# Eight dense FFN tiles ahead of the expert blocks, the router logits of all sequences in front, and eight weight pieces whose low halves are formed by accumulating DMA

### Which function is being tuned?

```python
xn = layernorm(x)                                   # x: (4, 512, 256)
h = rmsnorm(xn) * pre_norm_w
a = sigmoid(h @ w_a + decay_bias)
signal = sqrt(clip(1 - a * a, 1e-8)) * (sigmoid(h @ w_i) * (h @ w_v))
rec = scan(a, signal)                               # state = a * state + signal, along the sequence
x1 = xn + rec @ out_proj_w
h2 = rmsnorm(x1) * ffn_norm_w
gate, up = split(h2 @ w_gate_up)                    # 2 * 1024 columns
dense = x1 + (silu(gate) * up) @ w_down
vals, idx = top_k(xn @ w_router, 2); p = softmax(vals)
moe = sum over the 2 experts e of a token: p_e * (relu(xn @ w_fc[e]) ** 2 @ w_proj[e])
out = x + dense + moe
```

### Which lines change?

The expert blocks run beside tiles 8 to 24 instead of 4 to 19, with 8 bare tiles ahead of them and 7 behind. Output projection and transpose of sequence 1 stand between bare tiles (after tiles 4 and 6), on two PSUM banks of their own. The logits of all four sequences are formed before the first output projection, with hT of the sequences in other places; the choice of experts on VectorE moves up with them. VectorE normalises sequences 2 and 3 instead of ScalarE. For weight pieces 3 to 10 (all of the dense FFN's, and two of w_fc's) ScalarE writes minus the high half into the place of the low half (a second copy of the piece with scale -1), and a DMA that GpSimd issues adds the piece from DRAM onto it; before, GpSimd subtracted pieces 3 to 8 and VectorE 9 and 10. The first two tiles use the same Silu as the others.

The diff, cut:

```diff
+        hT = [(put(f"hT{c}_hi", [P, K, S], F32R, at), put(f"hT{c}_lo", [P, K, S], F32R, at + 4 * KB))
+              for c, at in enumerate((Wpj_hi_at, h2T_at[0], Wpj_hi_at + 8 * KB, Wpj_hi_at))]
...
+        BY_DMA = range(3, 11)
+        w_whole = {n: sem(f"w_whole{n}") for n in BY_DMA}
...
-        FIRST = 4
-        LAST = 19
-
-        PROJECT = {5: 1, 9: 2, 15: 3}
-        TURN = {6: 1, 12: 2, 18: 3}
+        FIRST = 8
+        LAST = 24
+
+        PROJECT = {11: 2, 17: 3}
+        TURN = {13: 2, 20: 3}
+
+        SLOTS, PROJECT_1, TURN_1 = 3, 4, 6
+
+        def aside(b):
+
+            return 6 if b == 1 else 0
...
                     if b == 0:
                         pe.wait_ge(wo_loaded, 16)
                         pe.wait_ge(xhT_copied, B)
+                    elif b == 1:
+                        pe.wait_ge(routed, 1)
+                        pe.wait_ge(count_taken, 1)
                     else:
...
                     if b == 0 and m in (0, 4):
-                        pe.wait_ge(w_lo, FFN_FIRST if m == 0 else FFN_ALL)
+                        pe.wait_ge(w_whole[3 if m == 0 else 6], 16)
...
+                    if b == 0 and m in (0, 4):
+                        pe.wait_ge(w_whole[4 if m == 0 else 7], 16)
...
-            for n in range(4):
-                aiv(0, n)
+            aiv(0, 0)
+            aiv(0, 1)
             transpose_x(1)
+            aiv(0, 2)
+            aiv(0, 3)
+            logits(0)
             aiv(0, 4)
             aiv(0, 5)
-            logits(0)
+            transpose_x(2)
             aiv(1, 0)
+            logits(1)
             aiv(1, 1)
-            transpose_x(2)
-            for n in range(2, 4):
-                aiv(1, n)
-            logits(1)
-            for n in range(4, 6):
-                aiv(1, n)
             transpose_x(3)
             logits(2)
+            aiv(1, 2)
+            logits(3)
+            aiv(1, 3)
             output_projection(0, 0)
             output_projection(0, 1)
-            logits(3)
-            for n in range(4):
+            aiv(1, 4)
+            aiv(1, 5)
+            count()
+            for n in range(6):
                 aiv(2, n)
-            count()
             transpose_h2(0, 0)
             transpose_h2(0, 1)
-            aiv(2, 4)
-            aiv(2, 5)
-            for n in range(6):
+            for n in range(5):
                 aiv(3, n)
             for d in range(FIRST):
                 gate_up(d, 0)
                 gate_up(d, 1)
-                if d == 2:
+                if d == 1:
+                    aiv(3, 5)
+                if d == SLOTS:
                     slots()
                 if d:
                     down(d - 1)
+                if d == PROJECT_1:
+                    output_projection(1, 0)
+                    output_projection(1, 1)
+                if d == TURN_1:
+                    transpose_h2(1, 0)
+                    transpose_h2(1, 1)
...
-                        pe.wait_ge(we_lo, 4)
+                        for n in range(FFN_ALL, BY_DMA[-1] + 1):
+                            pe.wait_ge(w_whole[n], 16)
+                        pe.wait_ge(we_lo, FFN_ALL + 4 - BY_DMA[-1] - 1)
...
-                A.activation(pieces[n][1][0], pieces[n][1][2], ACT.Copy).then_inc(w_hi, 1)
+                hi, lo, raw = pieces[n][1]
+                A.activation(hi, raw, ACT.Copy).then_inc(w_hi, 1)
+                if n in BY_DMA:
+                    A.activation(lo, raw, ACT.Copy, scale=-1.0).then_inc(w_minus, 1)
...
-                A.activation(gu[d % 2][:, :], ps[:, gu_bank(d), :], ACT.Sigmoid if d < 2 else ACT.Silu).then_inc(sg_ready, 1)
+                A.activation(gu[d % 2][:, :], ps[:, gu_bank(d), :], ACT.Silu).then_inc(sg_ready, 1)
...
-            normalise_x(1)
             split_h(0)
             copy_xh(0)
+            normalise_x(1)
             store_xh(1)
             decay(0, 0)
             decay(0, 1)
-            normalise_x(2)
+            split_h(1)
+            copy_xh(1)
             input_gate(0, 0)
             input_gate(0, 1)
-            split_h(1)
+            store_xh(2)
             decay_squares(0)
+            split_h(2)
             gains(0)
-            copy_xh(1)
-            store_xh(2)
-            normalise_x(3)
+            copy_xh(2)
+            store_xh(3)
+            split_h(3)
+            copy_xh(3)
             decay(1, 0)
             decay(1, 1)
-            split_h(2)
-            copy_xh(2)
-            store_xh(3)
+            weights_hi(3)
             input_gate(1, 0)
             input_gate(1, 1)
-            split_h(3)
-            copy_xh(3)
-            weights_hi(3)
+            decay_squares(1)
+            gains(1)
             squares(0)
             weights_hi(4)
-            normalise(0)
             decay(2, 0)
             decay(2, 1)
-            weights_hi(5)
+            normalise(0)
             input_gate(2, 0)
             input_gate(2, 1)
             split_h2(0)
...
+            decay_squares(3)
             input_gate(3, 0)
             input_gate(3, 1)
-            weights_hi(7)
+            gains(2)
+            gains(3)
             gate(0)
-            decay_squares(3)
-            weights_hi(8)
+            weights_hi(6)
             split_gu(0)
             gate(1)
-            for b in range(1, B):
-                gains(b)
+            weights_hi(7)
             split_gu(1)
             gate(2)
-            weights_hi(9)
-            weights_hi(10)
+            weights_hi(8)
             split_gu(2)
             gate(3)
+            weights_hi(9)
+            split_gu(3)
+            gate(4)
+            weights_hi(10)
+            split_gu(4)
+            squares(1)
+            gate(5)
             weights_hi(11)
+            split_gu(5)
+            normalise(1)
             weights_hi(12)
-            split_gu(3)
-            for n in range(13, 16):
-                weights_hi(n)
+            gate(6)
+            split_gu(6)
+            weights_hi(13)
+            split_h2(1)
+            gate(7)
+            weights_hi(14)
+            split_gu(7)
+            weights_hi(15)
             weights_hi(ALL - 1)
...
+            def normalise_x(c):
+                dve.wait_ge(rstd_ready, c + 1)
+                for j in range(J):
+                    t = J * c + j
+                    last = V.tensor_scalar(X[c][:, j, :], X[c][:, j, :], mv[:, t, 0:1], rn1[:, t:t + 1],
+                                           ALU.subtract, ALU.mult)
+                last.then_inc(xh_ready[c], 1)
...
             statistics(3)
+            normalise_x(2)
             split_h(1)
+            normalise_x(3)
+            scales()
             gated_value(0, 0)
             gated_value(0, 1)
-            scales()
+            split_h(2)
             signal(0, 0)
             signal(0, 1)
             cumulate(0, 0)
             recur(0, 0)
-            split_h(2)
+            split_h(3)
             cumulate(0, 1)
             recur(0, 1)
-            split_h(3)
+            take_logits()
+            top_two()
             gated_value(1, 0)
             gated_value(1, 1)
+            take_counts()
             add_residual(0, 0)
             add_residual(0, 1)
-            take_logits()
-            top_two()
-            take_counts()
             place_tokens()
+            signal(1, 0)
+            signal(1, 1)
             split_h2(0)
             gated_value(2, 0)
             gated_value(2, 1)
             blocks(0)
             blocks(1)
             gated_value(3, 0)
-            gated_value(3, 1)
             lanes(0)
             token_weights()
-            gate(0)
-            up(0)
             lanes(1)
             lanes(2)
+            lanes(3)
+            up(0)
+            gated_value(3, 1)
             split_gu(0)
-            lanes(3)
-            gate(1)
             up(1)
+            cumulate(1, 0)
+            split_gu(1)
+            recur(1, 0)
+            up(2)
             experts()
-            split_gu(1)
+            split_gu(2)
+            cumulate(1, 1)
+            up(3)
             block_list()
-            weights_lo(9)
-            up(2)
-            weights_lo(10)
-            split_gu(2)
-            signal(1, 0)
-            signal(1, 1)
+            recur(1, 1)
+            split_gu(3)
+            up(4)
             signal(2, 0)
+            split_gu(4)
+            add_residual(1, 0)
+            add_residual(1, 1)
             signal(2, 1)
-            up(3)
+            signal(3, 0)
+            up(5)
+            signal(3, 1)
+            split_gu(5)
             weights_lo(11)
+            up(6)
             weights_lo(12)
-            signal(3, 0)
-            signal(3, 1)
+            split_gu(6)
+            split_h2(1)
             weights_lo(13)
+            up(7)
             weights_lo(14)
...
+            def weights_whole(n):
+                pool.wait_ge(w_minus, n - BY_DMA[0] + 1)
```

(77 more changed lines are left out.)

7 lines of the change are left out of this document (3 added, 4 removed).

### What does the profiler show before the change?

How to read it: one execution, slowest core, us unless ns; L and a number is a source line. 1 busy time by engine, 2 the same in 40 slices (tenths; PEclk the granted TensorE clock), 3 DMA queues, 4 the chain that set the end, 5 groups by cost and what they waited for, 6 DMA issues and landing times.

```text
span 333.8 us, 5643 instructions
## 1 busy us (share of the span) xinstructions
PE 295.5 (89%) x1842; PEld 260.8 (78%) x1842; DVE 200.8 (60%) x460; ACT 171.5 (51%) x361; POOL 156.3 (47%) x130
## 2 busy tenths in 40 slices
PE   6589979957685889799899998999999989999993
PEld 6568868746574778698799997889999778888882
DVE  2277747889998984368845555884565552343332
ACT  2669737726836333664336557443655752222220
POOL 5523121500860335748765866786586664316000
PEclk9779979979969899979999999999999999999999
DMA  6999910007030102433433444334443452919931
GB/s 218 355 385 372 422 62 0 0 2 196 0 111 17 34 16 51 65 50 51 66 64 65 65 66 66 64 63 67 67 64 66 64 62 34 165 26 156 226 124 64
DMA packets 31228, 34.29 MB, mean 103 GB/s; under 512 B 5088, under 2 KB 28896, under 8 KB 31168
## 3 DMA queue, kind: packets, MB, share of 16 engines
q0 software_dynamic: 11712, 14.58, 27.7%
q1 hardware_dynamic: 16560, 17.25, 15.2%
q10 hardware_dynamic: 2928, 2.10, 2.0%
HBM read 22.06 MB, written 13.96 MB: 108 GB/s over the span
## 4 chain that ended last, share of the span: by engine, by line
PE 72%; DVE 15%; ACT 4%; issue 3%; DMA 2%; POOL 2%; SPq 1%; DVEq 0%; ACTq 0%; POOLq 0%
PE ps L353 60%; PE ps L411 5%; PE ps L545 4%; DMA X<-in_L_attn_x_dram 2%; PE ps L379 2%; ACT h L704 1%; DVE at_lane L1018 1%; PE ps L424 1%; DVE hT_lo L887 1%; DVE gu L1064 1%; PE ps L362 1%; DVE one_of L1028 1%; DVE dec L921 1%; DVE nblk L984 1%; DVE h2T_lo L936 1%
## 5 line engine op out<-in xcount | busy, mean ns | idle before, releaser
L1281 POOL DMA_INDIRECT xg<-xh_dram,gather_u x39 | 49.5, 1270 | 55.4 <-DVE picks L1094 30.5
L1290 POOL DMA_INDIRECT acc_dram<-yb,gather_u x39 | 62.4, 1599 | 15.2 <-issue 8.6
L353 PE MATMUL ps<-h2T_lo,Wgu_hi 128*128 128x512 f32 x128 | 43.4, 400 | 0.0
L353 PE MATMUL ps<-Wd_hi,guT_hi 128*128 128x256 f32 x128 | 37.2, 291 | 6.8 <-DVE guT_lo L1069 6.8
L353 PE MATMUL ps<-h2T_hi,Wgu_hi 128*128 128x512 f32 x128 | 40.8, 400 | 0.7 <-DVE h2T_lo L936 0.7
L1064 DVE TENSOR_TENSOR gu<-gu,ps 128x512 f32<-128x512 f32 x32 | 21.9, 685 | 30.9 <-PE ps L353 30.8
L353 PE MATMUL ps<-h2T_hi,Wgu_lo 128*128 128x512 f32 x128 | 40.2, 396 | 0.0
L353 PE MATMUL ps<-Wd_hi,guT_lo 128*128 128x256 f32 x128 | 37.0, 289 | 0.0
L353 PE MATMUL ps<-Wd_lo,guT_hi 128*128 128x256 f32 x128 | 37.0, 289 | 0.0
L724 ACT ACTIVATE gu<-ps 128x512 f32<-128x512 f32 x32 | 19.1, 597 | 34.1 <-PE ps L353 34.0
L1111 DVE TENSOR_TENSOR aT_lo<-ps,aT_hi 128x256 fp32r<-128x256 f32 x39 | 16.5, 424 | 27.4 <-ACT aT_hi L754 25.1
(11 more groups left out here) (167 smaller groups left out, 691.6 us busy)
## 6 DMA issues: line engine op xcount, KB each, us to landing
X<-acc_dram POOLq DMA_DIRECT2D x8, 512.0 KB, 9.1
acc_dram<-zero SPq DMA_DIRECT2D x1, 2176.0 KB, 14.3
X<-in_L_attn_x_dram SPq DMA_DIRECT2D x4, 512.0 KB, 8.0
Wgu_raw<-in_L_attn_w_gate_up_dram SPq DMA_DIRECT2D x4, 512.0 KB, 9.8
xh_dram<-X ACTq DMA_DIRECT2D x4, 512.0 KB, 7.5
Wfc_raw<-in_L_ffn_w_fc_dram SPq DMA_DIRECT2D x4, 512.0 KB, 11.5
Wpj_raw<-in_L_ffn_w_proj_dram SPq DMA_DIRECT2D x4, 512.0 KB, 4.0
out_dram<-X SPq DMA_DIRECT2D x3, 512.0 KB, 6.1
```

The lines of the kernel that those rows point to most:

```text
L353: return nc.tensor.matmul(dst, lhs, rhs, start=start, stop=stop, skip_group_check=group)
L1281: pool.indirect_dma_start(out=xg[i % XG][:, :], out_offset=None, in_=xh_dram, in_offset=bass.IndirectOffsetOnAxis(ap=gather_u[:, i:i + 1], ...
L1290: pool.indirect_dma_start(out=acc_dram[i % 2], in_=yb[i % YB][:, :], in_offset=None, compute_op=ALU.add, out_offset=bass.IndirectOffsetOnA ...
```

### How long did it take before?

| what | before |
| --- | --- |
| time, median of 3 (lowest to highest) | 336.8 us (336.75 to 338.13) |
| time of the profiled execution | 335.52 us |
| its span | 333.8 us |
| TensorE busy | 295.5 us (89%) |
| VectorE busy | 200.8 us (60%) |
| ScalarE busy | 171.5 us (51%) |
| GpSimd busy | 156.3 us (47%) |
| TensorE share of the chain that ended last | 72% |
| VectorE share of that chain | 15% |

### Faster or slower?

The kernel now needs 5.8% less time.

The changed kernel took 318.4 us (median of 4 runs, 315.9 to 320.9), the kernel before 337.0 us beside it: 18.6 us less. The ratio is 0.9417 (95% interval 0.9339 to 0.9496), or 5.8% faster; it compares fast runs only, without the changed kernel's slowest (320.93 us). That slowest run is the profiled one, while the trace of the kernel before is of an execution of 335.52 us, so the two traces show only 14.6 us of the difference.

A forecast was written before the change was run, and what follows sets the result against it. TensorE was taken to bound the kernel except in front, where 9 to 12 of its 16 us idle would come back; less 0 to 3 us at the end, likeliest gain 10 us, 336.8 to 327 us (321 to 334).

The forecast's parts named there:

- VectorE holds the first tiles up; that is what can be won: Front, 60 to 100 us: VectorE busy 37.2 of 40 us, TensorE only 30.5; 9 to 12 us of idle time come back.
- the 16 us of idle time from 60 to 130 us: TensorE's idle time in front, busy 53.6 of 70 us; 9 to 12 of the 16 us were to come back.
- The products stay the same, so only this idle time can be won: TensorE's matmuls over the whole kernel: unchanged, so the gain can come only from its 16 us of idle time in front.
- the granted clock of 0.83: TensorE's granted clock falls to 0.83 in front, between 60 and 100 us; no gain was assigned to it.
- The DMA additions should land ahead of their tiles: Weight pieces formed by DMA, with ScalarE's second copies, arrive in time; late pieces for tiles 0 and 4 were the feared case.
- VectorE keeps most of its list: VectorE up to the first block: loses two low halves and two gate products, gains two normalisations, stays nearly full.
- Four more bare tiles add TensorE work that VectorE can run beside: Behind the choice of experts: four bare tiles at 4.2 us each add 17 us of TensorE work.
- The end, 0 to 3 us of cost: Behind the last block: eight additions take 26 us, ending about 33 us after it; 0 to 3 us off the gain.

### Why was the prediction wrong in size?

Forecast was a gain of 10 us, to 327 us (321 to 334). Measured was 318.4 us, a gain of 18.6 us. The direction was right, the time lay below the range.

The main cause of the gain: before, VectorE set the pace up to the first expert block. From 60 us to the first expert product it was busy 43.6 of 46.4 us and TensorE 33.0. The change puts 21.6 us of TensorE's work (four tiles, a projection, a transpose) into that front part, at the price of only 5.1 us more of VectorE's. From the start of the span to the first expert product (all in us):

| kernel | TensorE work moved ahead | VectorE busy | product starts at | VectorE idle |
| --- | --- | --- | --- | --- |
| before | 0 | 76.3 | 106.4 | 30.1 |
| before, dense pieces' low halves by DMA | 0 | 68.6 | 98.1 | 29.5 |
| before, two more bare tiles | 8.5 | 85.6 | 117.7 | 32.1 |
| changed | 21.6 | 81.4 | 118.6 | 37.1 |
| changed, late choice | 21.6 | 81.9 | 112.2 | 30.3 |
| changed, GpSimd subtracts again | 21.6 | 91.8 | 115.3 | 23.5 |
| changed, GpSimd subtracts again, late choice | 21.6 | 91.2 | 122.0 | 30.7 |

In the kernel before and its two variants VectorE's idle time is nearly the same, so the sum of its work places the product. In the changed kernel that no longer holds: with 91.8 and 91.2 us of VectorE's work the product starts at 115.3 and at 122.0 us, with 81.4 and 81.9 us at 118.6 and at 112.2. Behind the product, the changed kernel and its variants take 200.3 to 201.4 us, against 205.8 before without the moved work, so the order of tiles and blocks also wins some 5 us there. With DMA halves and early choice both taken back, the kernel took 323.2 us (ratio 0.9652), 12.5 us of the gain.

- **"VectorE holds the first tiles up; that is what can be won": right.** TensorE's idle time fell from 38.3 to 29.3 us, by 9.0 us; of the 16 us of idle time from 60 to 130 us, 7.8 came back in the profiled run, where 9 to 12 were forecast.
- **"The products stay the same, so only this idle time can be won": the step that failed.** The same 1842 matmuls were busy 295.5 us before and 289.9 us after. Before, TensorE went back to work at a lowered granted clock behind waits of 3.5, 4.2 and 4.0 us (0.66, then 0.56 and 0.76, then 0.77 in stretches of 5 us, that is between the levels of 1.2 and 2.4 GHz), and this time counts as busy. The prediction quoted the granted clock of 0.83 and never priced it. Filling these three idle stretches of the kernel before with matmuls that nobody reads, with no wait shortened, took 3.8 us off (332.2 us). In the two traces 5.6 us of the 14.6 are matmuls done in less time, and this term was missing from the sum.
- **"The DMA additions should land ahead of their tiles": true, but the wrong question; the second term put at nothing.** They were priced only by the work they take off VectorE directly. In the kernel before they are worth 8.8 us alone (327.2 us), because GpSimd's subtractions had stretched five small VectorE operations from 1.6 to 10.5 us.
- **The prices do not add.** In the changed kernel, giving pieces 3 to 8 back to GpSimd cost nothing (316.0 us), and moving the choice of experts back cost nothing (315.9 us); both together, with two halves more on VectorE, cost about 7 us (323.2 against 316 us). The subtractions stretch VectorE's operations with the choice early as well as late (by 7.7 and 7.8 us in all). Only with subtractions and a late choice does the stretching fall ahead of a product that TensorE waits for: 3.5 us in the kernel before and 4.1 us with both taken back, at most 0.3 us with either one in place. That this wait, with the lowered clock behind it, is the whole of the 7 us is not shown.
- **"VectorE keeps most of its list": two errors that partly cancelled.** The forecast left out that the recurrence of sequence 1, 7.1 us, came ahead of the blocks, and that the stretching went away. The order taken without DMA halves and early choice gained 12.5 us, near the 10 forecast; the rest is what the forecast had at nothing. This split and the one into idle and busy time are two views of the same gain and do not add.
- **"Four more bare tiles add TensorE work that VectorE can run beside": right as a sum, wrong as a rule for each tile.** Two more bare tiles in the kernel before, with sequence 1's recurrence moved ahead of the blocks, gave 333.9 us against 335.6: they brought VectorE 10 us and TensorE 8.5. Repacking VectorE's list there gave 333.3 us. What the change adds beyond that is two further tiles and sequence 1's projection and transpose ahead of the first block.
- **The end, 0 to 3 us of cost: right, in its working too.** The eight additions took 26 us from the first issue to the last landing and ended 33 us after the last block, both as estimated, and the last Silu to the end of the span took 11.0 us instead of 10.2.

The traces give 14.6 us of the 18.6, since the changed kernel was traced in its slowest run. What stays open: how the 12.5 us divide between the two further bare tiles, sequence 1's projection and transpose out of the blocks, and the smaller parts of the change (the normalisations on VectorE, the Silu of the first two tiles). They weren't tried apart: with eight bare tiles the next tile already belongs to sequence 1 and needs its transpose.

### What carries over to other kernels?

Price a wait of TensorE twice: once for the idle time, once for the matmuls behind it that run at the lowered clock and show as busy time (here 9.0 and 5.6 us in the two traces). Where a small operation of VectorE takes ten times as long as its neighbours, look at what GpSimd does at that moment, but ask whether anything waits behind it, as 7.7 us of such stretching cost nothing in one kernel here. When two changes cure the same wait, test them together and apart, as taking back either alone may show nothing. Moving work ahead of a point helps only as far as it brings the idle engine more than the full one: compare both engines' sums up to that point first.

### What was not expected of the hardware?

- Operations of VectorE on 8 elements took 2.26 and 2.33 us instead of 0.17 beside a GpSimd subtraction of 1024 columns (2.4 us), and ended within 0.04 us of its end.
- 166 additional matmuls of 128 columns made the kernel before 3.8 us faster.
- The store of the token weights, 64 KB, landed 18.5 us after its issue. In the three kernels in which GpSimd's accumulating DMAs form the dense pieces it took 18.5, 13.1 and 13.6 us, in the other six 5.6 to 6.9 us, though SyncE issues the same three loads of 512 KB ahead of it in all nine. So the traces point to the accumulating DMAs, issued within a few us of it, and not to the loads; this was not tested apart.
- The same number of stretched VectorE operations (five, 7.7 and 7.8 us longer in all) cost nothing in one kernel and went with a loss of some 7 us in another.
